# Two mixtures of experts in a transformer tower: first layer with stationary, streamed weights, expert shares by mask, one sum in DRAM

### What is the reference?

```python
# first mixture (m0)
h = gelu(einsum('ecd,edf->ecf', xb, fc_w) + fc_b)
out = einsum('ecf,efd->ecd', h, pj_w) + pj_b
y = einsum('nec,ecd->nd', cb_weight, out)
# second mixture (m1)
g = einsum('bth,eh->bte', t, gate_w) + gate_b
top_vals, top_idx = top_k(g, 4);  route_w = softmax(top_vals)
h = einsum('nh,ech->nec', t_flat, mlp1_w) + mlp1_b
a = swiglu(h)                    # min(glu,7)*sigmoid(1.702 glu)*(clip(lin)+1)
y = einsum('nec,ehc->neh', a, mlp2_w) + mlp2_b
out_flat = einsum('neh,ne->nh', y, comb)
```

### What does the change do?

- Layer one is computed transposed: a 128-column piece of the weights is stationary and the turned tokens stream, so that the activated result needs no transposes before layer two. 4 matmuls of 384 columns become 12 of 128.
- The first-layer weights are no longer kept in SBUF for all experts: SyncE loads those of each tile's expert, 0.59 MB and a bias row, into a ring of four, when layer one has finished three tiles before.
- The share of a row is picked with a one-hot mask and a reduction in place of a copy at a register's address.
- The gate weights are loaded first, the second-layer weights after them, in both mixtures.
- There is one sum in DRAM for each mixture; a scatter waits for the one before it. Combine reads one sum, and its transposes and bias matmuls go in groups.

```diff
-                    if i >= 2:
-                        pool.wait_ge(sent[i % 2], 16 * (i // 2))
-                    pool.indirect_dma_start(out=sums[i % 2], out_offset=...
+                    if i >= 1:
+                        pool.wait_ge(sent[(i - 1) % 2], 16 * ((i - 1) // 2 + 1))
+                    pool.indirect_dma_start(out=sums, out_offset=...
...
+            @block.sync
+            def _(sp):
+                def load(i, r):
+                    if not isinstance(i, int) or i >= 4:
+                        sp.wait_ge(hid_ready, i - 3)
+                    e = sp.value_load(tile_expert[0:1, bass.ds(i, 1)], min_val=0, max_val=E - 1)
+                    sp.dma_start(w1[0:HC, r:r + 1, :, :], d["w1"][:, bass.ds(e, 1)]).then_inc(w1_in[r], 16)
+                    sp.dma_start(w1[HC:HC + 1, r:r + 1, 1, :], d["b1"][:, bass.ds(e, 1)]).then_inc(w1_in[r], 16)
...
-                    for c in range(2):
-                        rows = HC + c
-                        mm = nc.tensor.matmul(hid[par][:, o, 0:FH], xrT[0:rows, par, c, :],
-                                              w1_flat[0:rows, bass.ds(e * (2 * F) + c * F + o * FH, FH)],
-                                              start=c == 0, stop=c == 1)
+                    for o in range(2):
+                        for f in range(FH // P):
+                            for c in range(2):
+                                rows = HC + c
+                                mm = nc.tensor.matmul(hid[par][:, o, f * P:(f + 1) * P],
+                                                      w1[0:rows, r, c, o * FH + f * P:o * FH + (f + 1) * P],
+                                                      xrT[0:rows, par, c, :], start=c == 0, stop=c == 1)
...
-                    layer1(i, par, e, 0)
-                    turn_a(i - 1, 1 - par)
-                    layer1(i, par, e, 1)
+                    layer1(i, r, turn)
                     turn_x(i + 1, 1 - par, half)
                     layer2(i - 1, 1 - par, expert(i - 1))
...
-                    e = dve.value_load(tile_expert[0:1, bass.ds(i, 1)], min_val=0, max_val=E - 1)
-                    nc.vector.tensor_copy(share[:, bass.ds(i, 1)], xr[:, par, bass.ds(e + C, 1)])
+                    nc.vector.tensor_tensor(picked[:, par:par + 1, :], xr[:, par:par + 1, C:C + E], t["hot"][:, bass.ds(i, 1), :],
+                                            ALU.mult).then_inc(picked_ready, 1)
                     nc.vector.tensor_copy(xrT[0:HC, par, :, :], xt_ps[0:HC, 0:2 * P].rearrange("p (c t) -> p c t", c=2))\
                         .then_inc(x_moved, 1)
-                def move_a(i, par):
...
+                    dve.wait_ge(picked_ready, i + 1)
+                    nc.vector.tensor_reduce(share[:, bass.ds(i, 1)], picked[:, par, :], axis=AX.X, op=ALU.add)\
+                        .then_inc(share_ready, 1)
...
-                ahead = [(w1[0:HC, e, :, :], d["w1"][:, e]) for e in range(E)]
-                ahead.append((w1[HC:HC + 1, :, 1, :], d["b1"]))
-                if early:
-                    ahead += [(early[:, e, :, :], d["w2"][e]) for e in range(E)]
+                ahead = [(wg[:], d["wg"], gate_in)]
+                if "bg" in d:
+                    ahead.append((bg[:], d["bg"].partition_broadcast(P), gate_in))
+                ahead += [(w2[:, e, :, :], d["w2"][e], weights_in) for e in range(E)]
```

More of the change, by code:

```diff
@@ L231, in _, with normalise @@
                 store(B - 1)
-def normalise(nc, k, sem, tag, src, dst, dstT=None, gain=None, shift=None, rms=False, ahead=(), ahead_in=None):
+def normalise(nc, k, sem, tag, src, dst, dstT=None, gain=None, shift=None, rms=False, ahead=()):
     QT = NT // 4
@@ L261, in _ @@
                         sp.dma_start(shift_bc[:], shift.partition_broadcast(P)).then_inc(affine_in, 16)
-                    for to, source in ahead:
-                        sp.dma_start(to, source).then_inc(ahead_in, 16)
+                    for to, source, arrived in ahead:
+                        sp.dma_start(to, source).then_inc(arrived, 16)
             @block.vector
@@ L1346, in _, with route @@
                     mm.then_inc(projected, 1)
-def route(nc, k, sem, tag, d, x, xT, E, K, capacity, tiles, x_rows, t, weight, comb):
+def route(nc, k, sem, tag, d, x, xT, wg, bg, gate_in, E, K, capacity, tiles, x_rows, t, weight, comb):
     G = K if capacity else 1
@@ L1361, in sb @@
             return cx.enter_context(nc.sbuf_tensor(tag + name, shape, dt))
-        wg = sb("wg", [HC, 2, E])
-        bg = sb("bg", [P, E])
-        io_e = sb("io_e", [P, E])
+        io_e, tile_f = t["io_expert"], t["expert_f"]
         io_128 = sb("io_128", [P, NT])
@@ L1383, in route @@
         past = sb("past", [P, tiles, E])
-        tile_f = sb("tile_f", [P, tiles])
         rank_k = sb("rank_k", [P, K, NT])
@@ L1400, in route @@
         acc_total = cx.enter_context(nc.psum_tensor(tag + "acc_total", [P, 512], F32))
-        loads, iotas, rows_kept = sem(tag + "loads"), sem(tag + "iotas"), sem(tag + "rows_kept")
+        iotas, rows_kept = sem(tag + "iotas"), sem(tag + "rows_kept")
         logits_ready, chain, counted_ready, counts_ready, gap_ready, expo_ready = (sem(tag + x) for x in (
@@ L1428, in _ @@
             def _(pe):
-                pe.wait_ge(loads, 32 if "bg" in d else 16)
+                pe.wait_ge(gate_in, 32 if "bg" in d else 16)
                 for i in range(NT):
@@ L1553, in _, with list_tokens @@
                     do(V.tensor_tensor(comb[:], comb[:], prod[:, j], ALU.add))
-def list_tokens(nc, sem, tag, t, comb, x_rows, E, K, tiles, late, late_in):
+def list_tokens(nc, sem, tag, t, comb, x_rows, E, K, tiles):
     with ExitStack() as cx:
@@ L1572, in _ @@
                 sp.dma_start(x_rows[:, C:C + E].rearrange("(a p) e -> p a e", p=P), comb[:]).then_inc(comb_kept, 16)
-                for to, source in late:
-                    sp.dma_start(to, source).then_inc(late_in, 16)
                 sp.wait_ge(comb_kept, 16)
@@ L1595, in do @@
                     link(dve, chain, n, ins)
+                V.tensor_tensor(t["hot"][:], t["io_expert"][:].unsqueeze(1).to_broadcast([P, tiles, E]),
+                                t["expert_f"][:].unsqueeze(2).to_broadcast([P, tiles, E]), ALU.is_equal)
                 dve.wait_ge(used, K)
@@ L1625, in _, with experts @@
                     mm.then_inc(used, 1)
-def experts(nc, k, sem, tag, d, E, F, A, swiglu, tiles, t, x_rows, sums, w1, w2, weights_in, late_in):
+def experts(nc, k, sem, tag, d, E, F, A, swiglu, tiles, t, x_rows, sums, w2, weights_in):
     AC = A // P
@@ L1645, in ps @@
             return cx.enter_context(nc.psum_tensor(tag + name, shape, dt))
-        w1_flat = w1[:].rearrange("p e c f -> p (e c f)")
         w2_flat = w2[:].rearrange("p e c f -> p (e c f)")
+        w1 = sb("w1", [HC + 1, 4, 2, F])
+        w1_in = [sem(f"{tag}w1_in{i}") for i in range(4)]
         xr = sb("xr", [P, 2, C + E])
+        picked = sb("picked", [P, 2, E])
         share = sb("share", [P, tiles])
@@ L1663, in experts @@
             "x_turned", "x_moved", "hid_ready", "glu_ready", "gate_ready", "act_ready"))
-        lin_ready, mix_ready, a_turned, a_moved, y_ready, y_moved = (sem(tag + x) for x in (
-            "lin_ready", "mix_ready", "a_turned", "a_moved", "y_ready", "y_moved"))
+        lin_ready, mix_ready, y_ready, y_moved, picked_ready, share_ready = (sem(tag + x) for x in (
+            "lin_ready", "mix_ready", "y_ready", "y_moved", "picked_ready", "share_ready"))
         sent = [sem(f"{tag}sent{i}") for i in range(2)]
@@ L1679, in experts @@
         with nc.Block() as block:
+            @block.sync
[6 more added lines that the diff above has]
+                    sp.dma_start(w1[HC:HC + 1, r:r + 1, 1, :], d["b1"][:, bass.ds(e, 1)]).then_inc(w1_in[r], 16)
+                for i in range(4):
+                    load(i, i)
+                with sp.Fori(1, tiles // 4) as p:
+                    for r in range(4):
+                        load(4 * p + r, r)
             @block.gpsimd
@@ L1716, in turn_x @@
                     mm.then_inc(x_turned, 1)
-                def turn_a(i, par):
-                    pe.wait_ge(act_ready, i + 1)
[L1720 to L1731, removed]
-                    for c in range(2):
-                        rows = HC + c
-                        mm = nc.tensor.matmul(hid[par][:, o, 0:FH], xrT[0:rows, par, c, :],
-                                              w1_flat[0:rows, bass.ds(e * (2 * F) + c * F + o * FH, FH)],
-                                              start=c == 0, stop=c == 1)
-                    if o == 1:
-                        mm.then_inc(hid_ready, 1)
@@ L1740, in layer2, with layer1 @@
-                def layer2(i, par, e):
-                    pe.wait_ge(a_moved, i + 1)
+                def layer1(i, r, turn):
+                    par = r % 2
+                    pe.wait_ge(w1_in[r], 32 * turn)
+                    pe.wait_ge(x_moved, i + 1)
+                    ge(pe, act_ready, i - 1)
```

(116 more changed lines are left out.)

20 lines of the change are left out of this document (5 added, 15 removed).

### What did one profiled run look like?

The page is one execution under the profiler, slowest core; times in us unless marked ns, Lnnn a source line. Parts: engine busy times, 40 slices in busy tenths (PEclk is TensorE's granted clock), DMA queues, the critical chain, the costliest instruction groups (busy, mean ns, idle before and its releaser), DMA issues. The chain is left out here.

```text
span 3469.3 us, 37886 instructions
## 1 busy us (share of the span) xinstructions
PE 2750.9 (79%) x10392; PEld 1307.9 (38%) x10393; DVE 2334.3 (67%) x3007; ACT 1837.5 (53%) x2310; POOL 1518.7 (44%) x979
## 2 busy tenths in 40 slices
PE   7589889889889989797588469947999662688886
PEld 4233333333333333221344347723222131455553
DVE  2599999999989999674665332238777454555554
ACT  0489999999999999465245112222766500111111
POOL 2288888888889888300000024410011100344443
PEclk9699999999999999798689679966999865899997
DMA  2300000000000000220131401214221014222222
GB/s 83 89 24 0 0 0 0 9 0 0 0 0 10 0 0 0 46 57 22 39 94 49 134 14 29 32 48 125 44 44 30 3 38 102 72 34 36 34 36 63
DMA packets 99063, 124.83 MB, mean 36 GB/s; under 512 B 27770, under 2 KB 82872, under 8 KB 97232
## 3 DMA queue, kind: packets, MB, share of 16 engines
q1 hardware_dynamic: 69156, 92.84, 10.2%
q0 software_dynamic: 24320, 27.78, 4.7%
q10 hardware_dynamic: 5484, 2.96, 0.3%
HBM read 86.15 MB, written 38.73 MB: 36 GB/s over the span
## 5 line engine op out<-in xcount | busy, mean ns | idle before, releaser
L782 PE MATMUL mk_total<-mk_buf,ident 128*128 128x512 f32 x2304 | 1051.7, 603 | 160.2 <-ACT mk_buf L628 91.5
L782 PEld LDWEIGHTS mk_total<-mk_buf,ident 128*128 128x128 f32 x2304 | 423.1, 191 | 780.7 <-issue 433.0
L676 DVE SCALAR_TENSOR_TENSOR mk_lowest<-mk_buf,tab,mk_lowest 128x1024 f32<-128x1024 f32 x480 | 617.1, 1286 | 55.6 <-ACT mk_buf L617 32.4
L731 POOL TENSOR_TENSOR mk_buf<-mk_buf,mk_neg_max 128x2048 f32<-128x2048 f32 x144 | 652.2, 4561 | 0.0
L617 ACT ACTIVATE mk_buf<-keys,tab 128x1024 f32<-128x1024 f32 x480 | 565.5, 1226 | 1.9 <-PEq L495 1.9
L1156 DVE TENSOR_REDUCE a_top<-a_slot 128x2 f32<-128x1024 f32 (+3 forms) x384 | 419.6, 1121 | 145.4 <-PE a_slot L1016 103.2
L1098 ACT ACTIVATE a_pt<-a_score 128x512 f32<-128x512 f32 (+3 forms) x768 | 374.6, 563 | 179.4 <-PE a_score L1037 65.4
L1734 PE MATMUL m_e_hid<-m_w,m_e_xrT 96*128 x960 | 363.0, 501 | 41.8 <-DVE m_e_xrT L1789 41.3
L687 DVE SCALAR_TENSOR_TENSOR mk_buf<-mk_buf,tab,mk_snap 128x1024 f32<-128x1024 f32 x288 | 367.3, 1277 | 4.7 <-DVE mk_snap L684 3.7
L624 ACT ACTIVATE mk_buf<-mk_buf 128x2048 f32<-128x2048 f32 x144 | 274.4, 1905 | 94.4 <-DVE mk_buf L687 94.4
L628 ACT ACTIVATE mk_buf<-mk_buf,tab 128x1024 f32<-128x1024 f32 x288 | 312.7, 1133 | 0.4 <-POOL mk_buf L731 0.4
(11 more groups left out here) (305 smaller groups left out, 3222.9 us busy)
## 6 DMA issues: line engine op xcount, KB each, us to landing
m_w<-in_moe_w SPq DMA_DIRECT2D x32, 576.0 KB, 20.7
a_ks<-k_pieces SPq DMA_DIRECT2D x144, 64.0 KB, 2.8
a_qs<-q_pieces SPq DMA_DIRECT2D x132, 64.0 KB, 2.8
q_pieces<-p_piece SPq DMA_DIRECT2D x72, 96.0 KB, 1.9
a_ks<-k_pieces SPq DMA_DIRECT2D x36, 192.0 KB
a_qs<-q_pieces SPq DMA_DIRECT2D x33, 192.0 KB
m_sums<-mk_zeros SPq DMA_DIRECT2D x16, 384.0 KB, 4.7
k_pieces<-p_piece SPq DMA_DIRECT2D x64, 96.0 KB, 1.9
```

Of the source, the lines that this page charges most:

```text
L676: nc.vector.scalar_tensor_tensor(out=out, in0=buf[:, par, j, :], scalar=column(2, ch, g * G + j), in1=lowest[:] if j else snap[:], op0=ALU ...
L731: nc.gpsimd.tensor_tensor(part, part, neg_max[:, par, :].unsqueeze(1).to_broadcast([P, PART, W]), ALU.subtract).then_inc(off_pool, 1)
L782: mm = nc.tensor.matmul(total[par][:, w:w + 512], k["ident"][:], buf[:, par, j, w:w + 512], start=j == 0, stop=False)
```

### How long did it take before?

| what | value |
|---|---|
| TensorE busy, whole span | 79% |
| VectorE / ScalarE / GpSimd busy | 67% / 53% / 44% |
| first mixture, normalise starts | 1953.86 us |
| its steady tile | 5.44 us (first half of layer one starts at 2144.21, 2149.74, 2155.16) |
| second mixture, its early weight loads (16 x 0.59 MB) start | 2847.68 us |
| its gate matmuls start, when the gate bias has landed | 2891.79 us |
| its steady tile | 5.60 us |
| its last scatter is issued | 3428.28 us |
| combine starts | 3433.9 us |
| granted TensorE clock in the two steady stretches | 0.98 and 1.00 |

### What was predicted before the run?

TensorE was to need some 4.2 us a tile in the second stage, with scatter landings and streamed weights setting 4.4. Savings 40 + 12 - 10 + 96 + 20 = 158 us gave 3316, predicted as 3320 us, range 3260 to 3430.

### Faster or slower?

The edit saved 3.6% of the run time.

The kernel after takes 3344.76 us (median of 4 runs, 3338.59 to 3355.28) against 3470.64 us before: a ratio of 0.9642, 95% interval 0.9605 to 0.9678, or 126 us less. The profiled execution took 3345.31 us, span 3343.3 us.

What follows compares the result with a forecast made beforehand.

Steps and rivals of the forecast that it cites:

- The gate weights: Ahead of both expert stages: gate matmuls idle 15.10 and 27.02 us for queued weights; loading these first saves about 40 us.
- the second expert stage: Its 80 tiles were to fall from 5.60 to 4.4 us each, saving 96 us.
- combine: After each expert stage: small serial steps batched and one sum read, saving about 12 us for both mixtures.
- the first expert stage: Its 40 tiles, TensorE full at 5.44 us, lose six transposes, giving about 4.9 us each and saving 20 us.
- Layer one with stationary weights: Expert tiles: 24 instructions of 128 columns stream like 8 of 384, about 2.6 us as now, weight loads hidden.
- The register load: Second stage: VectorE's expert-number load precedes the input copy, for which TensorE idles 0.54 us a tile; this goes.
- The chain of scatters: Expert stages: a scatter lands in 3.5 us, so tiles take at least about 3.6; streamed weights make it 4.4.
- The forecast's case for a slower kernel: Both expert stages pace at 6.6 us by later-counted landings plus 1.5 us of stream: 3558 us; chance slower 0.10.
- The first tiles: Start of each expert stage: the first tile waits for its own weights, giving back 5 us per stage.

### Why was the prediction right, and where a step missed?

The forecast was 3320 us with a range of 3260 to 3430; measured were 3344.76. The direction and the range held. The sum had 158 us of savings for 126 measured. That it came this near is in part luck: the second expert stage gave 49 us less than forecast, while combine gave 11 more, the first expert stage 5 more and the rest 1 more.

**The gate weights.** The forecast took the whole idle time of the gate matmuls, 15.10 and 27.02 us, as on the path: about 40 us. The two stretches from normalise to the gate matmuls shrank by 14.4 and 25.6 us, 40.0 together, and the old kernel with nothing changed but the gate weights loaded first was 37.5 us faster. Right.

**Layer one with stationary weights.** The step was that 24 instructions of 128 columns stream as fast as 8 of 384, with the weight loads hidden, 2.6 us. They took 2.84 us from the first start to the last end, of which some 0.3 are the last one's own latency; that is 0.11 us each. Right. The Trainium skill, "TensorE: Matmul & The Clock Gate", section "LDWEIGHTS (loading the stationary operand)", gives a weight load as P/1.2 ns for P columns, an estimate of 107 ns for 128. The spacing of 0.11 us agrees, but 128 columns stream in each instruction too, and no run here shows which of the two sets it. TensorE's own tile came to 3.9 us (forecast 4.2) and to 4.85 in the first stage (forecast 4.9).

**The register load.** The forecast read the 0.9 us between the turn's end and VectorE's first work as the load of an expert number, and TensorE's idle 0.54 us as its price. With that load and the copy it steers replaced by a mask and a reduction, and nothing else changed in the old kernel, the gap fell to 0.14 us, a tile went from 5.60 to 4.96 us and the kernel was 45 us faster. Right.

**The chain of scatters: the step that failed.** It was priced as a landing of 3.5 us, so that a tile could take 3.6 us and the stream might bring it to 4.4; 96 us were to come from the second expert stage. The stage gave 41.9 us, 5.28 us a tile over its whole length. Two things were left out. First, a landing does not start the next scatter at once. With the weights loaded for the first four tiles only, and so no stream, the next scatter started 0.85 us after a landing of 3.6 us (medians), and scatters were 4.4 us apart: already more than the 3.9 us that TensorE needs. Second, with the stream some landings took up to 6.3 us, and every gather stands behind a scatter in GpSimd's order, so a late scatter makes the rows late. In the loop TensorE waited 43 us for gathered rows, against 4 without the stream, and the granted clock in the stage fell from 1.00 to 0.92; without the stream it stayed at 1.00.

With two sums again and all else as in the change, the stage took 334.4 us and the whole kernel 3261.9: the one sum costs 83 us of the gain. Without the stream, with the one sum, the stage took 374.0 us; with neither 334.8. So of the 88 us that the stage lost, 40 are the chain alone and 48 come when the stream is added to it; the stream by itself has no cost. How the 48 divide between longer landings, waits for rows and the lower clock is not shown. The forecast's case for a slower kernel counted landings from the end of a scatter's issue and 1.5 us more for the stream, 6.6 us a tile. It had the mechanism and oversized both terms: landings count from the start of the scatter, and the stream added 0.6 us a tile.

That the accumulating scatters to one sum must wait for each other at all is stated by the Trainium skill, "DMA: Bandwidth & Descriptors", section "Rules for kernel authors": an accumulate reads its destination and writes it later, so another one to the same bytes must wait for its semaphore. No run here overlapped two of them, and none shows a lost sum.

**Combine.** Forecast 12 us for both, measured 9.9 and 13.4, together 23.3. The direction was right and the term too small. With two sums put back, combine still took 20.0 and 18.8 us, against 29.6 and 28.7 before, so reading one sum is 3.8 of the 23.3 us; the rest goes to the batches, which were not tried by themselves.

**The first tiles** were to give back 5 us for each mixture, since they now wait for their own weights. From the start of the expert stage to its first layer one it is 9.3 us in the first mixture, 6.9 before, and 9.6 in the second, 6.5 before: 5.6 us more for both, where the forecast had 10. By the first scatter the second mixture has made it up (19.7 us after the stage's start, before and after), the first has not (21.3 and 18.9). All of it is within the expert stages: the first gave 19.9 us for a forecast of 15 net of these 5, the second 41.9 for 91.

**The main cause of the measured 126 us** is therefore a sum of three: 40 us of TensorE's idle time for gate weights, 62 us in the expert loops and 23 us in combine. In the second loop the masks alone give 50 us (414.4 us in place of 464.3). The rest of the change with two sums kept, above all layer one with stationary weights and no transposes behind it, gives 80 more (334.4), and the chain to one sum takes back 88. Layer one was not changed by itself in any run.

### What carries over to other kernels?

Merging two accumulators to save a read makes their writers a chain: price a link as landing plus the time to issue the next, with the landing as it is under the change's own DMA traffic, and compare it with the loop's new, shorter period, not with the old one. What stands behind such a wait in the same engine's order (here the gathers) is late too, and that is how a wait of an engine off the path reaches TensorE. A load that gates the next block belongs ahead of the bulk loads of later blocks on its queue, and a number in a register that an engine reads inside a loop can cost more than the work that it steers (here a gap of 0.9 us for a copy of 0.15 us).

### What did the runs show of the hardware?

- A scatter starts well behind what releases it. With one sum and no stream it started 0.85 us after the landing that it waited for (median of 39, the least 0.81). With two sums it waited for ScalarE's output instead and started 0.80 us after that output's end (3110.86 to 3111.66).
- A streamed 0.59 MB for each tile, 199 GB/s and a DMA share of 0.87, did not slow the loop while each scatter waited only for the one two tiles back (334.4 and 334.8 us with and without the stream).
- In the kernel after, when TensorE had waited for rows, the next layer two began about another 0.5 us late with no releaser named (10.8 us over the stage). Without the stream the same gap came in 51 tiles, 18.8 us, nearly always with no wait for rows in sight. TensorE loads an expert number just there, which in unstalled tiles does not show. That this load is the reason was not tried.
- Pieces that no edit touched moved by -4.4 and +6.0 us between the two profiled executions: a term of a few microseconds is not to be read from one pair of traces of this kernel.
